# The last stage of a recommender tower on one core: coefficients, sums and products a chunk ahead, cosines two chunks ahead

**Profiler page.** The page is one execution under the profiler, slowest core; times in us unless marked ns, Lnnn a source line. Parts: engine busy times, 40 slices in busy tenths (PEclk is TensorE's granted clock), DMA queues, the critical chain, the costliest instruction groups (busy, mean ns, idle before and its releaser), DMA issues. The chain is left out here.

```text
span 3471.4 us, 38444 instructions
## 1 busy us (share of the span) xinstructions
PE 3013.6 (87%) x13344; PEld 2458.6 (71%) x13344; DVE 1560.3 (45%) x1754; ACT 1059.6 (31%) x1335; POOL 886.0 (26%) x360
## 2 busy tenths in 40 slices
PE   8999999999999999979999999967777877047787
PEld 7887787778887887868888888856565656034555
DVE  2145255121156245115555555545666565386531
ACT  2123334122124224123333333334343333012222
POOL 4444444444444444425000000011112121000000
PEclk9999999999999999989999999988898889578888
DMA  4322345452232344452212122232232322632200
GB/s 146 97 97 91 104 145 160 158 150 91 96 96 91 121 145 123 145 193 86 64 57 72 50 71 73 73 109 82 91 130 87 108 85 73 263 132 105 103 25 1
DMA packets 194243, 363.33 MB, mean 105 GB/s; under 512 B 14065, under 2 KB 118513, under 8 KB 184434
## 3 DMA queue, kind: packets, MB, share of 16 engines
q1 hardware_dynamic: 193138, 362.18, 31.6%
q0 software_dynamic: 1024, 0.07, 0.1%
HBM read 267.82 MB, written 94.38 MB: 104 GB/s over the span
## 5 line engine op out<-in xcount | busy, mean ns | idle before, releaser
L205 POOL TENSOR_TENSOR w_lo<-raw,w_hi 128x1024 fp32r<-128x1024 f32 x272 | 675.8, 2485 | 851.1 <-ACT w_hi L221 851.1
L415 PE MATMUL acc<-act_hi,w_hi 128*128 128x512 f32 x1664 | 653.0, 392 | 30.9 <-DVE act_lo L377 14.1
L416 PE MATMUL acc<-act_lo,w_hi 128*128 128x512 f32 x1664 | 649.7, 390 | 0.0
L417 PE MATMUL acc<-act_hi,w_lo 128*128 128x512 f32 x1664 | 649.6, 390 | 0.0
L221 ACT ACTIVATE w_hi<-raw 128x1024 fp32r<-128x1024 f32 x272 | 287.9, 1059 | 949.6 <-PE acc L417 936.8
L415 PEld LDWEIGHTS acc<-act_hi,w_hi 128*128 128x128 f32 x1664 | 313.9, 189 | 101.9 <-issue 17.2
L416 PEld LDWEIGHTS acc<-act_lo,w_hi 128*128 128x128 f32 x1664 | 314.0, 189 | 66.0 <-issue 1.0
L417 PEld LDWEIGHTS acc<-act_hi,w_lo 128*128 128x128 f32 x1664 | 313.8, 189 | 65.5
L1288 PE MATMUL wops<-o_hi,wo_hi 128*128 128x512 f32 x256 | 118.6, 463 | 166.0 <-issue 86.1
L842 PE MATMUL proj<-s_hi,wt_hi 128*128 128x512 f32 x512 | 207.9, 406 | 20.3 <-DMA s_lo<-s_scratch 15.8
L620 POOL TENSOR_TENSOR pt<-w_t,mask 128x2048 f32<-128x2048 f32 x16 | 58.4, 3650 | 615.8 <-DVE w_t L800 615.8
(11 more groups left out here) (199 smaller groups left out, 5245.2 us busy)
## 6 DMA issues: line engine op xcount, KB each, us to landing
raw<-in_enc_w SPq DMA_DIRECT2D x272, 512.0 KB, 3.5
s_scratch<-stage SPq DMA_DIRECT2D x128, 256.0 KB, 4.4
s_hi<-s_scratch SPq DMA_DIRECT2D x16, 1024.0 KB, 4.8
s_lo<-s_scratch SPq DMA_DIRECT2D x16, 1024.0 KB, 6.8
o_scratch<-o_out SPq DMA_DIRECT2D x64, 256.0 KB, 3.7
z_scratch<-z_out SPq DMA_DIRECT2D x32, 512.0 KB, 3.1
u_scratch<-u_out SPq DMA_DIRECT2D x32, 512.0 KB, 4.0
unit<-u_scratch SPq DMA_DIRECT2D x8, 2048.0 KB, 12.7
```

The lines of the kernel that those rows point to most:

```text
L205: pool.tensor_tensor(dst, raw[:, u, :], hi.bitcast(F32), ALU.subtract).then_inc(lo_done, 1)
L415: pe.matmul(acc[u][:, :], wh, hi[:, kk, :], start=kk == 0, stop=False)
L416: pe.matmul(acc[u][:, :], wh, lo[:, kk, :], start=False, stop=False)
L417: last = pe.matmul(acc[u][:, :], wl, hi[:, kk, :], start=False, stop=kk == KT - 1)
```

**Timings so far.**

| what | value |
|---|---|
| median of 3 runs | 3474.27 us (3473.92 to 3477.12) |
| the profiled execution's own time | 3473.19 us |
| its span in the profile | 3471.4 us |
| first products of the last stage taken by TensorE (`turn_r`) | at 3067.64 us of the span |
| TensorE, busy over the whole span | 3013.6 us (87%) |
| VectorE, busy over the whole span | 1560.3 us (45%) |
| ScalarE, busy over the whole span | 1059.6 us (31%) |
| a 2048 KB load of `unit`, median from issue to landing | 12.7 us |

**Task.**

```python
phase = arctan2(Ii * Rj - Ri * Ij, Ri * Rj + Ii * Ij)
f = cos(phase) * strength[..., None]
sup_r = einsum('bijd,bjd->bd', f, R);  sup_i = einsum('bijd,bjd->bd', f, I)
norm = sqrt(sum(sup_r ** 2 + sup_i ** 2, axis=-1) + 1e-08);  sup_r /= norm;  sup_i /= norm
mr = sup_r @ meas_Mr.T - sup_i @ meas_Mi.T
mi = sup_r @ meas_Mi.T + sup_i @ meas_Mr.T
amp = sqrt(mr ** 2 + mi ** 2)
z = gelu(_ln(amp @ post_W.T + post_b))
h = relu(concatenate([z, r_x], axis=1) @ W_top1 + b_top1)
h = relu(h @ W_top2 + b_top2)
y = h @ W_top3
```

**Patch.** In VectorE's list `cosines` is cut into `products` and `flags`, without a change in what they compute. Chunk 0's products, flags and sums and chunk 1's products and flags now stand ahead of the loop; in turn c VectorE then does the amplitude of chunk c-1, the sums of chunk c+1, the products of chunk c+2, the statistics of chunk c-1, the flags of chunk c+2 and the normalization of chunk c-1. ScalarE forms the first coefficients of chunks 0 and 1 ahead of its loop and those of chunk c+2 as the last thing in turn c; the squares of the measurement, `measured_squares`, move from the end of turn c to the start of turn c+1. Waits for the loads of constants move from the start of the three engines' lists to their first use. TensorE's order stays, and so do SyncE's loads.

```diff
--- before.py
+++ after.py
@@ -1532,6 +1532,8 @@
                 act.activation(amp_t[:, :], ampp[:, :], ACT.Copy).then_inc(amp_t_set, 1)
 
             def gelu(c):
+                if c == 0:
+                    act.wait_ge(post_in, 48)
                 act.wait_ge(y_turned, c + 1)
                 wait(act, h1_done, c)
                 for k in range(DT):
@@ -1545,6 +1547,8 @@
                 act.activation(h1[:, :, :].rearrange("p t b -> p (t b)"), zp[:, :], ACT.Relu).then_inc(h1_set, 1)
 
             def relu2(c):
+                if c == 0:
+                    act.wait_ge(top_in, TOP_IN)
                 act.wait_ge(h2_done, c + 1)
                 wait(act, y_done, c)
                 for t in range(T2):
@@ -1556,31 +1560,30 @@
                 act.activation(y_out[:, c, :], yp, ACT.Copy).then_inc(y_copied, 1)
 
             act.wait_ge(made, 3)
-            act.wait_ge(post_in, 48)
-            act.wait_ge(top_in, TOP_IN)
+            first_coefficients(0)
+            first_coefficients(1)
             for c in range(CH + 2):
-                if c < CH:
-                    first_coefficients(c)
-                if 2 <= c:
-                    variance_root(c - 2)
                 if 1 <= c <= CH:
+                    measured_squares(c - 1)
                     amp_root(c - 1)
-                if c < CH:
-                    keep_turned(c)
-                if 1 <= c <= CH:
                     keep_amp(c - 1)
                 if 2 <= c:
                     gelu(c - 2)
+                if c < CH:
+                    keep_turned(c)
+                if 2 <= c:
                     relu1(c - 2)
+                if 1 <= c <= CH:
+                    variance_root(c - 1)
+                if 2 <= c:
                     relu2(c - 2)
-                if 2 <= c:
                     keep_y(c - 2)
-                if c < CH:
-                    measured_squares(c)
+                if c + 2 < CH:
+                    first_coefficients(c + 2)
 
         @block.vector
         def _(dve):
-            def cosines(c):
+            def products(c):
                 v = c % 2
                 dve.wait_ge(u_in[v], 32 * (c // 2 + 1))
                 wait(dve, cos_set, c)
@@ -1591,6 +1594,9 @@
                 for s, a, b in SHIFTS:
                     last = dve.tensor_tensor(cos[:, v, a:b], unit[:, v, 0, 0:N - s], unit[:, v, 0, s:N], ALU.mult)
                 last.then_inc(cos_part, 1)
+
+            def flags(c):
+                v = c % 2
                 dve.wait_ge(part_set, c + 1)
                 for s, a, b in SHIFTS:
                     last = dve.tensor_tensor(part[:, a:b], part[:, a:b], flag[:, v, 0:N - s], ALU.add)
@@ -1630,6 +1636,8 @@
                 dve.tensor_tensor(amp[:, :], m_sq[:, 0, :], m_sq[:, 1, :], ALU.add).then_inc(amp2_set, 1)
 
             def statistics(c):
+                if c == 0:
+                    dve.wait_ge(post_in, 48)
                 dve.wait_ge(post_done, c + 1)
                 wait(dve, y_turned, c)
                 dve.tensor_tensor(y[:, :], postp[:, :], bias[:, 0, :], ALU.add).then_inc(y_set, 1)
@@ -1644,19 +1652,24 @@
                 dve.wait_ge(rs_set, c + 1)
                 dve.tensor_scalar(y[:, :], y[:, :], mv[:, 0:1], rs[:, 0:1], ALU.subtract, ALU.mult).then_inc(y_norm, 1)
 
-            dve.wait_ge(post_in, 48)
-            cosines(0)
+            products(0)
+            flags(0)
+            sums(0)
+            products(1)
+            flags(1)
             for c in range(CH + 2):
-                if c + 1 < CH:
-                    cosines(c + 1)
-                if 2 <= c:
-                    statistics(c - 2)
-                if c < CH:
-                    sums(c)
-                if 2 <= c:
-                    normalize(c - 2)
                 if 1 <= c <= CH:
                     amplitude(c - 1)
+                if c + 1 < CH:
+                    sums(c + 1)
+                if c + 2 < CH:
+                    products(c + 2)
+                if 1 <= c <= CH:
+                    statistics(c - 1)
+                if c + 2 < CH:
+                    flags(c + 2)
+                if 1 <= c <= CH:
+                    normalize(c - 1)
 
         @block.tensor
         def _(pe):
@@ -1673,6 +1686,7 @@
 
             def measure(c, r, x):
                 if r == 0 and x == 0:
+                    pe.wait_ge(meas_in, 32)
                     wait(pe, m_sq_set, c)
                     pe.wait_ge(sup_t_set, c + 1)
                 a, w = ((0, r), (2 - r, 1 - r))[x]
@@ -1699,6 +1713,8 @@
                 last.then_inc(amp_turned, 1)
 
             def post(c):
+                if c == 0:
+                    pe.wait_ge(post_in, 48)
                 wait(pe, y_set, c)
                 pe.wait_ge(amp_t_set, c + 1)
                 for k in range(DT):
@@ -1714,6 +1730,8 @@
                 last.then_inc(y_turned, 1)
 
             def top1(c):
+                if c == 0:
+                    pe.wait_ge(top_in, TOP_IN)
                 pe.wait_ge(z_t_set, c + 1)
                 for t in range(T1):
                     o = zp[:, t * P:(t + 1) * P]
@@ -1739,9 +1757,6 @@
                 last.then_inc(y_done, 1)
 
             pe.wait_ge(made, 3)
-            pe.wait_ge(meas_in, 32)
-            pe.wait_ge(post_in, 48)
-            pe.wait_ge(top_in, TOP_IN)
             for c in range(CH + 2):
                 if c < CH:
                     turn_sup(c)
```

**Predicted.** The prediction took TensorE's 36.3 us, or a VectorE and ScalarE ring of 36, to set turns of 36 to 37 us. Savings of 33 (start), 72 (six turns) and 3 (tail) sum to 108: 3366 us, range 3350 to 3386.

**Effect.** Change in run time: -3.5%.

The changed kernel takes 3353.74 us (median of 4 runs, 3352.31 to 3354.12) against 3474.10 us: a ratio of 0.9652, with a 95% interval of 0.9635 to 0.9668. The profiled span went from 3471.4 to 3352.3 us, which is 119.1 us less.

A forecast was written before the change was run, and what follows sets the result against it.

The forecast's parts named there:

- 33 us at the start: Stage start: TensorE begins near 3029 instead of 3067.6, 38 us earlier, less a few given back in the second turn.
- 72 us from six turns at 12 us each: Steady turns: each falls from 48.9 us to 36 to 37, about 12 us less, in six turns.
- 3 us in the tail: End of the stage, the tail: a gain of perhaps 3 us.
- TensorE's floor: Steady turn: TensorE's own loop, one of two that can set the turn, at its earlier busy time of 36.3 us.
- the ring of VectorE and ScalarE: Steady turn: VectorE's 30.1 us plus four coefficients and two squares on ScalarE, some 35 us, with handoffs 36.
- A loss of about 5 us in the second turn: Second turn: gives back a few us; chunk 0's squares and amplitude wait behind chunk 2's flags and coefficients, near 3083.
- The way to a slower time: Turns: squares and statistics tie both engines into one ring, 36 + 30 us each, time near 3595 us; chance slower 0.03.

**Why the prediction was right, and which of its terms were off.**

**The main cause.** The kernel took 3353.7 us instead of 3474.1 because TensorE, whose work sets the last stage's turns, no longer waits for VectorE's and ScalarE's work of the same turn. A steady turn fell from 49.5 us (mean of four) to 34.5. Of the 14.94 us, 12.28 are waiting (12.62 us of a turn without matmuls before, 0.34 after) and 2.66 are TensorE's own work running faster (36.85 us busy before as a mean of four turns, 34.19 after). The waiting has two parts: 10.27 us for the products, in the gap between two turns, and 2.0 us for ScalarE's copy of the turned amplitude, which moved forward in ScalarE's list. With the sums and products put back into their own turn (the coefficients with them, one chunk ahead instead of two) the gap came back, 9.1 us long, the turns were 46.05 us and the kernel took 3418.7 us. The copy kept its new place there, and its wait stayed at 0.34 us.

**The forecast.** It said 3366 us with a range of 3350 to 3386, from three savings: 33 us at the start, 72 us from six turns at 12 us each, and 3 us in the tail, 108 in all. The trace has 119.1.

**The start was sized right.** The first transposes of the stage begin 39.95 us earlier; 38 were expected. Most of it is the wait for the constants: moved alone, on the old order, it made the kernel 26.7 us faster (3446.1 us), and put back alone, in the new order, it cost 25.2 us (3378.9 us). So the two gains add up. The rest is the second chunk's cosines, which no longer stand ahead of the first sums: where they did again, with the sums put back into their own turn, the first transposes began 12.7 us later (3040.4 us).

**What divides the whole.** Three runs lie in a row: moving the waits took the kernel from 3472.8 to 3446.1 us; the new lists with the sums and products still in their turn took it to 3418.7 (the turns went from 49.4 to 46.05 us, 2.0 of it from the earlier copy of the amplitude and 1.2 from a shorter gap); sums and products a chunk ahead took it to 3353.7. That is 26.7, 27.4 and 65.0 us; of the 65.0, 12.7 are at the start.

**The term that was mis-sized: the turn.** The forecast took TensorE's floor as 36.3 us, its busy time in the turn before, and the ring of VectorE and ScalarE (a loop in which the two wait for each other once in each turn) as 36. So it gave a turn 12 us, and a steady one gained 14.9. The floor was 34.2, because the busy time before held the price of the gap: in the steady turns the granted clock was 0.84 to 0.88, a mix of its two levels of 1.2 and 2.4 GHz, and 0.60 to 0.70 from the end of the measurement to the next transposes. After a wait of 10.27 us the next turn's first 32 matmul records (the transposes of the real part) took 5.21 to 5.78 us, and in every other turn the matmuls of the layer behind the amplitude (`postp`) took 5.37 us instead of 3.67. Without the gap the granted clock was 1.00, the level of 2.4 GHz, in all steady turns, and the same 32 records took 3.82 us in the timeline. The Trainium skill, "TensorE: Matmul & The Clock Gate", section "What's actually happening", says that the clock is gated by how busy the array has been, with only a full and a half rate; the trace agrees, since the kernel with its gap put back fell to 0.88 again and to 36 to 37 us of busy time.

**VectorE's ring** (amplitude, sums, products, statistics, flags, then ScalarE's coefficients and squares, and the next amplitude) takes 33.3 us, not 36: that is the time from the first amplitude (3081.0) to the second (3114.3) in the opening (turns 0 to 2), where it runs without waiting for TensorE. The forecast had counted ScalarE's six steps in it at 0.81 us each, 4.9 us; the squares are shorter, and the six took 3.9. So TensorE sets the steady turn, and VectorE's wait for the norms grows from turn to turn (1.60, 2.87 and 4.08 us) by about the difference between 34.5 and 33.3.

**The cost of the opening was too small, and the errors cancelled in part.** A loss of about 5 us in the second turn was allowed for, because squares and amplitude of chunk 0 wait behind the flags and coefficients of chunk 2. That happened: the squares began at 3079.9, close to the 3083 that was named. But ScalarE's list holds the same trap one turn earlier: the copies of turn 0's result stand behind the coefficients of chunk 1, and TensorE waited 13.8 us for them. Turn 0 became 4.25 us longer, and turns 1 and 2 gained 7.3 and 8.1 us where a steady turn gained 14.9. Six turns (1 to 6) at 14.94 us would have given 89.6 us, 17.6 more than the 72 of the forecast; the opening fell 18.7 us short of that, 13.7 more than the 5 that were allowed for. These two errors nearly cancel, and that is luck: with an opening as cheap as the forecast had it, the kernel would by these numbers have taken some 3340 us, which is below the range. With cosines and coefficients only one chunk ahead, and the two lists put in the order that goes with it, the kernel took 3333.6 us, the steady turns stayed at 34.53 us, and turns 0 to 2 took 20.4 us less: the second chunk of lead cost 20 us and gave the steady turn nothing. The Trainium skill, "PSUM — Partial Sum Buffer", section "Engine vs sequencer instructions", calls the queues of ScalarE and VectorE strict FIFO; the trace agrees, since a copy whose data were there at 3037.6 started at 3049.8, behind coefficients that had waited for their cosines.

**The last turn and the tail.** Three us were forecast for the tail and it gave 3.1 (38.6 to 35.5 us behind the last measurement), but the last turn itself, which the sum left out, gave another 5 us.

**The way to a slower time** that was named, both engines tied into one ring of 66 us (its terms give 3592 us, not the 3595 that was written), did not come about: the layer whose statistics VectorE needs is done 12 us into the turn, and VectorE reaches the statistics 18 us into it (3198.2 in the turn that begins at 3180.2).

**What to carry to other kernels.**

When the engine that bounds a stage waits in each turn for another engine's work of that same turn, move that work a turn ahead, and count the slower matmuls behind the gap as part of the gap: the busy time of a turn with a gap is no floor for the turn without it. Give it only as much lead as closing the gap needs: each further set that stands ahead in an in-order list delays the first turns, here by 20 us of 139 that could be had. Place the waits for constants at the first use; here that was 25 to 27 us whatever the order.

**What the runs showed of the hardware.**

A load of 4 KB (`gb`) took 31.4 us from issue to landing, while the first chunk's 3 MB landed after 10. It was issued 5 us after them, behind some 13 MB on the same queue, and in the 36 us from the first issue to its landing the DMA engines moved 399 GB/s, some 14 MB in all. That its place in the queue is the cause was not tested by moving it. The price of TensorE's slower clock behind a gap was not the same in all turns: with a wait of 10.27 us each time, the busy time alternated between 36.3 and 37.4 us from turn to turn.
